# A decoder layer on eight cores: another fetch order of weight chunks, and three more products in high and low parts

**Trace summary.** How to read it: one execution, slowest core, us unless ns; L and a number is a source line. 1 busy time by engine, 2 the same in 40 slices (tenths; PEclk the granted TensorE clock), 3 DMA queues, 4 the chain that set the end, 5 groups by cost and what they waited for, 6 DMA issues and landing times.

```text
span 305.2 us, 4823 instructions; the slowest of 8 cores (297.0 to 305.2 us)
## 1 busy us (share of the span) xinstructions
PE 282.3 (93%) x1742; PEld 195.8 (64%) x1742; DVE 234.5 (77%) x436; ACT 191.4 (63%) x309; POOL 74.1 (24%) x65
## 2 busy tenths in 40 slices
PE   7499989899998899898999999999999999899995
PEld 6244454576566476665667676476676679788873
DVE  4638587986899879885999976989866845788771
ACT  7227669876976495868577687966544734844320
POOL 5700201450326022405232231244025200000011
PEclk9789999999999999999999999999999999999999
DMA  4998999584869694918296694766955359230000
GB/s 128 310 345 223 322 326 328 161 259 170 278 230 289 246 328 148 374 43 332 108 361 203 237 370 158 282 209 232 383 213 198 113 170 389 60 141 2 0 2 34
DMA packets 11743, 66.41 MB, mean 218 GB/s; under 512 B 1928, under 2 KB 2824, under 8 KB 4936
## 3 DMA queue, kind: packets, MB, share of 16 engines
q1 hardware_dynamic: 11720, 66.11, 62.2%
HBM read 65.58 MB, written 0.52 MB: 217 GB/s over the span
## 4 chain that ended last, share of the span: by engine, by line
PE 65%; ACT 11%; DVE 9%; DMA 8%; issue 6%; SPq 1%; DVEq 0%; ACTq 0%
PE project L931 21%; PE out_sum L931 17%; DMA ring<-w_in_dram 8%; PE transposed L904 7%; PE project L937 7%; PE mixed L1008 4%; DVE low L307 4%; ACT high L465 3%; DVE conv L750 2%; PE decay_logs L996 2%; PE decay_logs L1134 2%; PE project L1161 1%; ACT bc L506 1%; ACT conv L506 1%; ACT L520 1%
## 5 line engine op out<-in xcount | busy, mean ns | idle before, releaser
L307 DVE TENSOR_TENSOR low<-ring,high 128x2048 fp32r<-128x2048 f32 (+1 forms) x36 | 79.6, 2232 | 5.4 <-PE project L937 3.3
L465 ACT ACTIVATE high<-ring 128x2048 fp32r<-128x2048 f32 (+1 forms) x31 | 56.5, 1827 | 9.9 <-DMA ring<-w_in_dram 9.9
L750 DVE SCALAR_TENSOR_TENSOR conv<-transposed,cw,conv 128x127 f32<-128x127 f32 (+2 forms) x192 | 50.6, 340 | 11.9 <-ACT conv L506 11.9
L931 PE MATMUL out_sum<-ring,gm 128*128 128x512 f32 x128 | 57.8, 594 | 0.0
L432 POOL TENSOR_TENSOR xch<-hsT,dtT 128x512 f32<-128x512 f32 x16 | 18.8, 1178 | 142.8 <-ACT hsT L465 142.8
L931 PE MATMUL project<-high,xh 128*128 128x512 f32 (+1 forms) x128 | 51.7, 404 | 0.8 <-ACT xh L465 0.7
L931 PE MATMUL project<-low,xh 128*128 128x512 f32 (+1 forms) x128 | 49.3, 385 | 0.0
L931 PE MATMUL project<-ring,xT 128*128 128x512 f32 x88 | 42.7, 625 | 4.4 <-DMA ring<-w_in_dram 4.4
L931 PEld LDWEIGHTS out_sum<-ring,gm 128*128 128x128 f32 x128 | 23.5, 190 | 23.5 <-issue 22.9
L937 PE MATMUL project<-high,xl 128*128 128x512 f32 (+1 forms) x128 | 33.8, 386 | 0.0
L506 ACT ACTIVATE conv<-transposed,cb,cw 128x128 f32<-128x128 f32 x64 | 24.0, 457 | 12.4 <-PE transposed L904 12.4
(11 more groups left out here) (157 smaller groups left out, 389.3 us busy)
## 6 DMA issues: line engine op xcount, KB each, us to landing
ring<-w_in_dram SPq DMA_DIRECT2D x36, 1024.0 KB, 9.9
ring<-w_out_dram SPq DMA_DIRECT2D x16, 1024.0 KB, 7.9
ring<-wq_dram SPq DMA_DIRECT2D x4, 768.0 KB, 5.7
ring<-wo_dram SPq DMA_DIRECT2D x4, 768.0 KB, 8.3
ring<-w_ffn_dram SPq DMA_DIRECT2D x1, 1024.0 KB, 4.8
ring<-wk_dram SPq DMA_DIRECT2D x1, 768.0 KB, 4.7
ring<-wv_dram SPq DMA_DIRECT2D x1, 768.0 KB, 4.2
ring<-lora_dram SPq DMA_DIRECT2D x1, 512.0 KB, 5.4
```

Source lines behind the costliest of these rows:

```text
L307: subtract(lo, raw, hi.bitcast(F32), ALU.subtract).then_inc(s_low, 1)
L465: nc.scalar.activation(dst, src, ACT.Copy, **kw).then_inc(done, 1)
L750: stt(dst[:, c, back:S], src[:, c * S:(c + 1) * S - back], cw[:, tile + c, tap:tap + 1], dst[:, c, back:S], ALU.mult, ALU.add).then_inc(s_ ...
L931: ins = mm(dst, x, w, start=start and k == 0, stop=stop and not lows and k == len(terms) - 1)
```

**Starting point.**

| | before |
|---|---|
| time, median of 3 runs | 320.5 us (318.04 to 322.36) |
| the profiled execution's own time | 307.08 us |
| span of its slowest core | 305.2 us (297.0 to 305.2 over the cores) |
| PE busy | 282.3 us, 93% |
| PE weight loads busy | 195.8 us, 64% |
| DVE busy | 234.5 us, 77% |
| ACT busy | 191.4 us, 63% |
| POOL busy | 74.1 us, 24% |
| PE without a gap | 200 to 240 us |
| transfers of dtb, al and the first chunk, issued at | 1.69, 2.16 and 2.63 us |
| first projection on PE | 13.18 us |
| PE's waits for hsT and for the decays in the loop | 1.8 and 1.3 us |
| load of the Exp table on ACT ahead of `pr` | 261.49 us, 1.28 us |
| read from memory | 65.58 MB, 217 GB/s over the span |

**Task.**

```python
# mixer, x normed, S = 128 is one chunk of the scan
proj = x @ in_proj_w.T                   # gate 8192, hs 8192, B 1024, C 1024, dt 128
hBC = silu(causal_conv4(hs, B, C) + conv_b)
dt = clip(softplus(dt + dt_bias), 0, 100)
L = exp(segsum(dt * -exp(A_log)))        # per head, 128 x 128
Y = einsum(C, B, L, hs * dt) + hs * D
g = Y * silu(gate)
g = g * rsqrt(mean(g * g, group) + eps)  # 8 groups of 1024
x = x + (g * norm_w) @ out_proj_w.T
# cross attention
q = norm(x) @ Wq.T
k, v = concat([ctx, norm(x)]) @ Wk.T, concat([ctx, norm(x)]) @ Wv.T
x = x + softmax(q @ k.T * scale) @ v @ Wo.T
# linear
x = x + norm(x) @ W.T + bias + 2 * lora
```

**Change tried.**

- CHUNKS, the order of fetching, and USES, the order in which TensorE uses chunks, become two lists. The gate chunk of t + 1 is fetched ahead of the out chunk of t - 1, and wk ahead of the last out chunk. In turn 14 TensorE projects the gate ahead of the out product, and in turn 15 it multiplies k of the context ahead of it; the last out product goes behind v of the context.
- The out chunks 13, 14 and 15 are split, and g is split for them (`gh` by ACT, `gl` by DVE). A fourth buffer of low parts (LOWS).
- The loads of dt_bias and A_log go from SP's queue to ACT's; the context is loaded late in the loop.
- Copies and roundings on ACT and DVE change their places: the first tap of B and C, the rounding of wq 2, the roundings at the start. A one-column Exp is put on ACT ahead of the second query.

```diff
--- before.py
+++ after.py
@@ -40,7 +40,8 @@
 SQ = QUADS // SETS
 STEP_MAX, DROP = 88.0, 2.0 ** 15
 SLOT = KT * CH
-RING, HIGHS, LOWS = 6, 5, 3
+RING, HIGHS, LOWS = 6, 5, 4
+FINE = 13
 DECAYS = 5
 BURST = 4
 DT_OPS, LN_OPS, POOL_CONSTANTS = 18, 3, 12
@@ -48,11 +49,12 @@
 
 def schedule():
 
-    project, units, chunks = [], [], []
+    project, units, chunks, uses = [], [], [], []
 
     def add(kind, i, unit):
         project.append((kind, i))
         chunks.append((kind, i))
+        uses.append((kind, i))
         if unit:
             units.append((kind, i))
 
@@ -65,14 +67,18 @@
             add("hs", t + 2, True)
         for kind, i in extra(t):
             add(kind, i, True)
+        if 0 < t < NB - 2:
+            uses.append(("out", t - 1))
+        if t + 1 < NB:
+            add("gate", t + 1, False)
+        if t >= NB - 2:
+            uses.append(("out", t - 1))
         if t >= 1:
             chunks.append(("out", t - 1))
-        if t + 1 < NB:
-            add("gate", t + 1, False)
-    chunks += [("out", NB - 1), ("wk", 0), ("wq", 0), ("wv", 0)]
-    chunks += [("wq", kv) for kv in range(1, XKV)] + [("wo", kv) for kv in range(XKV)]
-    chunks += [("lora", 0), ("ffn", 0)]
-    return project, units, chunks
+    wq, wo = [("wq", kv) for kv in range(XKV)], [("wo", kv) for kv in range(XKV)]
+    chunks += [("wk", 0), ("out", NB - 1), wq[0], ("wv", 0)] + wq[1:] + wo + [("lora", 0), ("ffn", 0)]
+    uses += [("out", NB - 1), ("wk", 0)] + wq[:3] + [("wv", 0), wq[3]] + wo + [("lora", 0), ("ffn", 0)]
+    return project, units, chunks, uses
 
 
 def extra(t):
@@ -82,16 +88,15 @@
 
 CB_AT = 7
 START = [("hs", 0), ("B", 0), ("C", 0)]
-PROJECT, UNITS, CHUNKS = schedule()
-USES = [c for c in CHUNKS if c != ("wv", 0)]
-USES.insert(USES.index(("wq", 2)) + 1, ("wv", 0))
-
-
-
-
-
-SPLIT = {"hs": "act", "gate": "act", "B": "act", "C": "act", "wk": "act", "wv": "act", "wq": "act", "wo": "vector", "ffn": "vector"}
-SPLITS = [c for c in CHUNKS if c[0] in SPLIT and c not in START + [("gate", 0), ("hs", 1), ("hs", 2), ("gate", 1)] + [("hs", 3)] + [("hs", t + 3) for t in range(2, NB - 3, BURST)]]
+PROJECT, UNITS, CHUNKS, USES = schedule()
+
+
+
+
+
+SPLIT = {"out": "act", "hs": "act", "gate": "act", "B": "act", "C": "act", "wk": "act", "wv": "act", "wq": "act", "wo": "vector", "ffn": "vector"}
+SPLITS = [c for c in CHUNKS if c[0] in SPLIT and c not in START + [("gate", 0), ("hs", 1), ("hs", 2), ("gate", 1)] + [("hs", 3)] + [("hs", t + 3) for t in range(2, NB - 3, BURST)]
+          and (c[0] != "out" or c[1] >= FINE)]
 
 
 def high_done(kind, i):
@@ -158,7 +163,6 @@
         dsk = sb("dsk", [128, NH])
         nw = sb("nw", [128, INTER // 128])
         lw = sb("lw", [128, 1])
-        cin = sb("cin", [128, D])
         dtT = sb("dtT", [128, NH])
 
 
@@ -193,6 +197,7 @@
             ysum = sb1("ysum", [128, CH])
             g = sb1("g", [128, CH])
             gm = sb1("gm", [128, CPT, S])
+
             ss = sb1("ss", [128, NB])
             gv = sb1("gv", [128, NG])
             gr = sb1("gr", [128, NG])
@@ -209,6 +214,9 @@
                 kq = sb3("kq", [128, 2, XW])
                 v = sb3("v", [128, 2, XW])
                 kT = sb3("kT", [128, XKV, 2, S])
+                gh = sb3("gh", [128, CPT, S], F32R)
+                gl = sb3("gl", [128, CPT, S], F32R)
+                cin = sb3("cin", [128, D])
 
         with ExitStack() as tail:
             def sb2(name, shape, dt=F32):
@@ -248,7 +256,7 @@
         s_hsT, s_hsTe, s_xch, s_dhs = sem("hs_transposed"), sem("hs_rows"), sem("hs_dt"), sem("hs_d")
         s_diff, s_exp, s_m = sem("decay_logs_done"), sem("decays"), sem("decay_products")
         s_y, s_y1, s_g, s_ss = sem("y_product"), sem("y_added"), sem("gated"), sem("squares")
-        s_gT, s_gm = sem("g_transposed"), sem("g_weighted")
+        s_gT, s_gm, s_gh, s_gl = sem("g_transposed"), sem("g_weighted"), sem("g_high"), sem("g_low")
         s_gs, s_gv, s_gr, s_res = sem("group_squares"), sem("group_variance"), sem("group_root"), sem("residual_added")
         s_cinT, s_ch2, s_cl = sem("context_transposed"), sem("context_high"), sem("context_low")
         s_xp, s_xe = sem("qkv_product"), sem("qkv_rows")
@@ -342,8 +350,6 @@
             whole = {"wk": wk_d, "wv": wv_d, "lora": lora_d, "ffn": w_ffn}
             sp.dma_start(res[:, :], x_d).then_inc(s_x, 16)
             sp.dma_start(wdt[:, :, :].rearrange("p k h -> p (k h)"), w_dt).then_inc(s_wdt, 16)
-            for tile, value in ((dtb, dt_bias), (al, a_log)):
-                sp.dma_start(tile[:, :], value).then_inc(s_par0, 16)
             chunk(0)
             chunk(1)
             sp.dma_start(cw[:, :, :].rearrange("p t k -> p (t k)"), conv_w).then_inc(s_par, 16)
@@ -366,8 +372,10 @@
                 sp.dma_start(tile[:, :], value).then_inc(s_skip, 16)
             for n in range(RING, len(CHUNKS)):
                 chunk(n)
+                if n == CHUNKS.index(("out", NB - 5)):
+                    sp.wait_ge(s_diff, NB)
+                    sp.dma_start(cin[:, :], ctx_d).then_inc(s_ctx, 16)
                 if n == RING + 4:
-                    sp.dma_start(cin[:, :], ctx_d).then_inc(s_ctx, 16)
                     sp.dma_start(lw[:, :], lora_w).then_inc(s_par2, 16)
             sp.wait_ge(s_res, NG)
             sp.dma_start(bias[:, :], bias_d).then_inc(s_bias, 16)
@@ -475,6 +483,8 @@
                 if n == 2:
                     copy(xT[:, :, :], tiles(T0[:, :]), s_xT)
 
+            for tile, value in ((dtb, dt_bias), (al, a_log)):
+                act.dma_start(tile[:, :], value).then_inc(s_par0, 16)
             act.wait_ge(s_pc, 6)
             copy(seg_l[64:128, :, :], after[64:128, :].unsqueeze(1).broadcast_to([64, QUADS, S]), s_quad2)
             x_ready(0)
@@ -530,6 +540,12 @@
                 if b >= DECAYS:
                     act.wait_ge(s_y, b - DECAYS + 1)
                 nc.scalar.activation(decay[:, b % DECAYS].rearrange("p h l -> p (h l)"), DF[:, :], ACT.Exp).then_inc(s_exp, 1)
+
+            def g_high(t):
+                act.wait_ge(s_gm, t + 1)
+                if t > FINE:
+                    act.wait_ge(s_used, done("out", t - 1))
+                copy(gh[:, :, :], gm[:, :, :], s_gh)
 
             def squares(t):
                 act.wait_ge(s_g, t + 1)
@@ -561,8 +577,8 @@
             decays(0)
             rows("hs", 2)
             decays(1)
+            first_tap("hs", 2)
             decays(2)
-            first_tap("hs", 2)
             decays(3)
             silu("hs", 1)
             for t in range(NB):
@@ -570,8 +586,14 @@
                 ahead = t > 0 and t + 2 < NB
                 for b in late[:1]:
                     decays(b)
+                if late:
+                    for kind, i in extra(t - 1):
+                        first_tap(kind, i)
+                if t == 1:
+                    rows("hs", 3)
                 if ahead:
                     take("hs", t + 3)
+                if ahead and t > 1:
                     rows("hs", t + 2)
                 for b in late[1:2]:
                     decays(b)
@@ -581,24 +603,28 @@
                     first_tap("hs", t + 2)
                 for b in late[2:3]:
                     decays(b)
-                if t < NB - 1:
-                    take("out", t)
+                if t > FINE:
+                    g_high(t - 1)
                 if t == NB - 2:
                     act.wait_ge(s_cinT, 1)
                     copy(ch[:, :, :], tiles(T1[:, :]), s_ch2)
-                    take("out", NB - 1)
+                    take("out", t)
+                    take("wk", 0)
                 if t == NB - 1:
-                    take("wk", 0)
+                    take("out", t)
                 if not late and ahead:
                     first_tap("hs", t + 2)
                 for kind, i in extra(t):
                     rows(kind, i)
                 for b in late[3:]:
                     decays(b)
-                take("gate", t + 2)
+                if t:
+                    take("gate", t + 2)
                 if t + 1 < NB:
                     hs_rows(t + 1)
                 squares(t)
+                if not t:
+                    take("gate", 2)
                 if t + 1 < NB:
                     gate(t + 1)
                 for kind, i in extra(t - 1):
@@ -606,22 +632,26 @@
                 if t + 2 < NB:
                     silu("hs", t + 2)
                 for kind, i in extra(t):
-                    first_tap(kind, i)
+                    if not burst(t + 1):
+                        first_tap(kind, i)
+                if t == FINE:
+                    take("out", t)
             take("wq", 0)
+            g_high(NB - 1)
 
 
             take("wv", 0)
             act.wait_ge(s_xp, 1)
             qkv_rows(PJ[0], kq[:, 0])
             take("wq", 1)
-            take("wq", 2)
             act.wait_ge(s_xp, 2)
             qkv_rows(PJ[1], v[:, 0])
+            x_ready(1)
             kq_ready(0, kT[0:XD, :, 0, :], T1)
```

(61 more changed lines are left out.)

**Forecast.** TensorE, busy 93% of the span, was taken to bound the kernel; -0.9 - 2.5 - 1.35 - 1.2 + 1.3 = -4.65 us, 1.5%, gave 316 us, range 309 to 321 in 8 of 10.

**After the run.** Slower: a run takes 7.4% more time than it did.

| | before | changed |
|---|---|---|
| median of 6 runs of each | 318.18 us (304.78 to 322.36) | 329.59 us (327.58 to 340.85) |
| ratio | 1 | 1.0743, 95% interval 1.0468 to 1.1018 |
| second comparison, on another occasion | 306.16 us (304.10 to 306.84) | 312.15 us (311.78 to 312.44) |
| ratio there | 1 | 1.021, 95% interval 1.0163 to 1.0257 |

The change made the kernel slower.

The account below looks back on a forecast made before the run.

Parts of the forecast that it names:

- the price of the move: Last out product moved right before the second norm: some 1.3 us of sum and centring on DVE no longer covered.
- the bare norm: Second norm's sum and centring on DVE, until then covered by v's product: some 1.3 us now bare, added.
- DVE and ACT get three more roundings and g's parts, where both have room: Added work on DVE and ACT for the split out products, entered in the sum at no cost.
- The first chunk: TensorE's 4.4 us wait at the start: about 0.9 us saved by moving two small loads to another queue.
- The late chunks: TensorE's waits for `pre`, `hsT` and decays, several following late chunks: 2.5 us saved with gate chunks ahead of out chunks.
- The split out products: Last three out products from f32, 3.60 us, to parts, 3.05 us: about 0.45 us saved each, 1.35 in all.
- The Exp table: Its 1.28 us load ahead of the 1.4 us wait for `pr` moves into ACT's idle time: about 1.2 us saved.
- The way to slower: Out chunks behind the gates land late, 0.8 us at each of 14 in the loop: 327 us; slower by over 2%, chance 0.04.
- the 13 us between timed and profiled runs: Timed runs above the profiled one, unplaced; if late chunks make it, the new order gains more, so the range is wider.

Follow-up runs that it names:

- the front of the change alone: Changed kernel's fetch order, moved loads and ScalarE/VectorE orders, with last three out products in f32 and tail product order of the kernel before: 298.71 us, ratio 0.9786 to it.

**Why the prediction was wrong.**

The forecast was 316 us, 1.5% faster (range 309 to 321), with 4% for slower by 2%. The kernel took 329.59 us in the first comparison, ratio 1.0743. In the second it took 312.15 us and was 2.1% slower (1.6 to 2.6%). That 312.15 lies inside the range is luck: the kernel before took 306.16 us there, and 316 us had been counted down from 320.5.

**The main cause.** Behind the transposes of g's last block TensorE went straight on to v of the context, whose low part VectorE had not made, and stood 5.6 us; before, the last out product (3.4 us) and k's product (2.1 us) covered that. With the last out product alone put back ahead of v's product the kernel took 305.02 us, ratio 0.9985 to before, where the changed one has 1.021. With the whole tail as before and only the front of the change it took 298.71 us, ratio 0.9786, so all of the loss lies in the tail. It is the order of two lists against each other, and VectorE's added work on top. With the out products back in f32 and the new order kept, v's wait was still 4.5 us (308.93 us), while VectorE stood idle 4.7 us, held by one instruction that waits for TensorE; with the two low parts moved ahead of that instruction it was 1.05 us (302.72 us). The Trainium skill, PSUM — Partial Sum Buffer, section "Engine vs sequencer instructions", calls VectorE's queue strict FIFO; this trace agrees, with 4.7 us of idle time ahead of two roundings that, once moved, were ready 3.4 us sooner. All this explains the 2.1%; what the other 5% of the first comparison owe to the kernel is open.

**The first step that failed** was the price of the move. The prediction had v's product cover the sum and the centring, and put down +1.3 us for the last out product right before the second norm. I looked at what v's product covered once it stood ahead of the norm, and not at what covered v's own low part. The stretch from turn 14 to the first product of the second norm's rows took 23.4 us before and 31.3 to 32.7 with the new order and the out products in f32: 8 to 9 us, of which the bare norm is 1.3. With VectorE's two roundings moved as well it took 26.5 us.

**The second step that failed** was "DVE and ACT get three more roundings and g's parts, where both have room". It was read from busy shares. In that stretch VectorE's work rose from 17.2 to 24.5 us, more than the 23.4 us that the stretch had: three low parts of chunks take 6.8 us and three of g 2.1, and one rounding of 2.3 us moved out of it. So TensorE had to wait, 2.1 us at the first split out product, and the whole stretch came to 35.0 to 36.5 us, some 4 more than with f32 out products.

**A third miss: the clock,** for which the sum had no term. Behind the wait of 5.6 us the granted clock was 0.50 to 0.56 on all eight cores, and behind the one of 2.1 us it fell on four of them, to 0.53 on core 7. There TensorE worked 3 to 4 us at the lower level (1.2 GHz), at 0.32 us for a matmul of 384 columns where it is 0.17 at 2.4 GHz. With the long wait filled by 45 transposes the clock stayed at 1.00 up to 250 us and the stretch was 33.7 us and not 35.0 to 36.5. The Trainium skill, TensorE: Matmul & The Clock Gate, section "What's actually happening", has the clock at half rate by default and released by activity; the trace agrees, with 0.50 behind the idle stretch and 1.00 where it was filled. The same shows at the start, next.

**The first chunk, forecast -0.9 us.** Too small: the start of the slowest core shortened by 5.0 us. The term held the earlier issue (1.72 in place of 2.63 us) and left out what follows from a shorter wait: behind 1.16 us of waiting the first twelve matmuls took 5.42 us at a granted clock of 1.00, behind 4.38 us 7.95 at 0.68. That is 2.5 of the 5.0 us; the first projection starting at 11.88 and not 13.18 us is 1.3. That so much was there to gain holds for the slow cores only: before, three cores had waits of 1.28 to 1.47 us and took 5.42 us too. No run moves the two small loads alone, so their share is not shown.

**The late chunks, forecast -2.5 us.** Right on the slowest core, where the loop from the first `mixed` to turn 14 went from 183.5 to 180.9 us. On the three fastest cores it took 180.4 to 181.1 us before as well, though ACT waited for chunks there too, and on the middle of the eight it fell from 182.5 to 180.8. Of ACT's waits for the ring between 75 and 112 us at most one of 0.46 us is left on a core.

**The split out products, forecast -0.45 us each.** Right as a duration: at a granted clock of 1.00 one took 2.9 us (234.53 to 237.44) and not 3.4. But each costs VectorE 3 us (2.28 and 0.69), and VectorE was what TensorE waited for.

**The Exp table, forecast -1.2 us.** Right in size: the wait for `pr` fell from 1.4 to 0.5 us, and the last stretch from 56.0 to 54.9 us with the front of the change alone; no run moves the table's load by itself. In the changed kernel that stretch took 54.8 us on four cores and 56.4 on the other four, where a spell at the lower clock fell into it.

**The bare norm, forecast +1.3 us.** Right for what it names: TensorE waits 1.29 us for `xn`. It is the smaller part of what the move cost.

**The way to slower** that I named, out chunks landing late, did not come: TensorE waits for the ring only in the first 20 us. The front alone, with out chunks behind the gates, took 298.71 us, ratio 0.9786. And the 13 us between timed and profiled runs, which I took for a possible sign of late chunks, were none: in the later comparisons the kernel before took 305.44 and 306.16 us, with the same order of chunks.

So on the slowest core the start and the loop, 3.4 us expected, gave 7.7, the tail of the mixer cost 12.2 where my terms for it cancelled to 0, and the sum turned its sign.

**What to carry to other kernels.**

When a product is moved, ask for both engines' lists: what did it cover where it stood, and what will the next instruction on TensorE wait for. A wait is set by the place of the needed part in the other engine's list, so look for the instruction ahead of it that itself waits, before counting busy shares; moving two independent roundings ahead of it was worth 6 to 7 us here. Before trading f32 matmuls for parts, add up the rounding engine's work in that very stretch: here 0.5 us of TensorE was paid with 3 us of VectorE, which had no room for it. And read a gain or a loss on every core: most of what the front gained here was the spread between the cores.

**What was not expected of the hardware.**

The first wait decides more than its length. The kernel before ran its first twelve matmuls in 5.42 us on core 3, at a granted clock of 1.00, behind 1.28 us of waiting for the first chunk; in 7.11 on cores 0 and 5, behind 3.94 and 2.71; in 6.93 on core 7, at 0.78, behind 4.25; and in 7.95 on core 6, at 0.68, behind 4.38. This, with loops of 180.4 to 183.9 us, made the spans of its cores differ by 8.2 us; with the front of the change alone they differ by 2.1.

A lower clock cost nothing where a wait followed. Behind the 2.1 us wait of the changed kernel core 0 stayed at 1.00 and then waited 1.71 us for the low part of wk; core 7 fell to 0.53, was slower through the same work, and waited under 0.2 us. From the first matmul of out product 13 to the first of k's product both took 6.3 us. Behind the 5.6 us wait no such wait absorbed all of it: filling it with transposes gave back 1.3 to 2.8 us of the stretch.
